# A graph-attention kernel: the attention loop's GpSimd work moved to DVE, PSUM emptied by ACT four banks at a time

### Which function is being tuned?

```python
# x: 4096 x 1024, adj: 4096 x 4096 of 0 and 1, H = 16 heads of DH = 64
seq = (x @ W_seq).reshape(N, H, DH)
score1 = jnp.einsum('nhd,d->hn', seq, a1)
score2 = jnp.einsum('nhd,d->hn', seq, a2)
scores = jax.nn.leaky_relu(score1[:, :, None] + score2[:, None, :], negative_slope=0.2)
scores = scores + (1.0 - adj)[None, :, :] * -65500.0
attn = jax.nn.softmax(scores, axis=-1)
hidden = jnp.einsum('hij,jhd->ihd', attn, seq).reshape(N, D_IN) @ W_out + b_out
y = layernorm(x + elu(hidden))
```

### What does the change do?

POOL does nothing in the loop any more, except the first head's chunks ahead of it. `combine` and `chunk` are DVE operations, put between the masks of the following block. ACT alone empties PSUM, four banks with one instruction. The compare buffer and `pos` become one ring of 8 slots (`state`), `neg` has 8 slots too, and PE multiplies the first two and the last two pairs of a block bank by bank. SP's program differs only in the semaphore that it waits for ahead of a stage load.

```diff
             def evacuate(g):
                 if not isinstance(g, int) or g > 0:
                     act.wait_ge(s.hid_stored, 2 * g * DMA)
+                for h in range(2):
+                    ks = slice(h * SIDE, (h + 1) * SIDE)
+                    act.wait_ge(s.bank_ready, 2 * g + h + 1)
+                    nc.scalar.activation(ev[:, ks, :, :].rearrange("p k b c -> p k (b c)"), ps[:, ks, 0:2 * V2],
+                                         ACT.Copy).then_inc(s.bank_free, 1)
...
+            def combine(step, g, head, part):
+                hl = ev.rearrange("p k b c -> p (k b) c")
+                if step == 0:
+                    dve.wait_ge(s.bank_free, 2 * (g + 2))
+                    nc.vector.tensor_tensor(hl[:, :, 0:V1], hl[:, :, 0:V1], hl[:, :, V1:V2], ALU.add)
...
+                    # 1: times the row factors, 128x1040; 2: sum of both sides, 128x520
+                    # 3: reciprocal, 4: scale, 128x8; 5: multiply, 6: fp16 copy, 128x512
...
+                elif step == 7:
+                    nc.vector.tensor_tensor(hid_part[1], ev[:, :, 0, 0:DH], hid_part[0], ALU.subtract)\
+                        .then_inc(s.hout_made, 1)
...
+            def chunk(step, c, head, part, par):
+                if step == 0:
+                    dve.wait_ge(s.rhs_made, c)
+                    dve.wait_ge(s.stage_loaded, (c - NB + 1) * 2 * DMA)
+                    nc.vector.tensor_scalar(vcol[:, :, :], col[:, :, :], ginv[:, bass.ds(head, 1)], None, ALU.mult)
...
+                    # for each of 2 sides: multiply 128x512, copy 128x8, fp16 copy and subtract 128x520
...
+            def beside(q, done, new):
+                if done is not None:
+                    if AHEAD <= q < AHEAD + 3:
+                        combine(q - AHEAD, *done)
+                    elif q == AHEAD + 3:
+                        combine(3, *done)
+                        combine(4, *done)
+                    elif AHEAD + 3 < q <= AHEAD + 6:
+                        combine(q - AHEAD + 1, *done)
+                if new is not None:
+                    if q == AHEAD + 6:
+                        chunk(0, *new)
+                    elif q == AHEAD + 7:
+                        chunk(1, *new)
+                        chunk(2, *new)
...
+                    step(g, hd + b // NB, b % NB, b % 2, (hd + n // NB, n % NB, n % 2),
+                         (g - 1, hd, m), (g + NB, hd + b // NB + 1, b % NB, par))
...
                     store_hidden(hd, b, g)
                     next_row(g, b % 2)
-                    sp.wait_ge(s.rhs_step, RS * (g + 5))
+                    wait_alone(sp, "sp", s.rhs_made, g + 5)
                     load_stage(hd + c // NB, c % NB)
```

More of the change, by code:

```diff
@@ L54, with released @@
 AHEAD = 3
[L55 to L60, removed]
+RING = 8
+SIDE = BLK // 2
+def released(q):
+    return max(q, 1)
 RS = 9
@@ L94, in build @@
         adjT = sb("adjT", [P, NT, N], U8, ph13)
-        s1 = sb("s1", [P, H, NT], F32, ph13)
+        row2 = sb("row2", [P, 2, H, NT], F32, ph13)
+        s1 = row2[:, 0, :, :]
         s2 = sb("s2", [P, H, NT], F32, ph13)
@@ L141, in build @@
         prod0_at = seq0_at + NT * DH
-        vcol0_at = prod0_at + 2 * CT * V1
+        vcol0_at = prod0_at + CT * V1
         seq0 = spare[:, seq0_at:prod0_at].rearrange("p (t d) -> p t d", d=DH)
[L144 to L148, removed]
+        prod0 = spare[:, prod0_at:vcol0_at].rearrange("p (t c) -> p t c", c=V1)
+        vcol0 = spare[:, vcol0_at:vcol0_at + 2 * CT].rearrange("p (t b) -> p t b", b=2)
+        hid_part = [ev.rearrange("p t b c -> p t (b c)").bitcast(F16)[
+            :, :, 2 * V1 + i * DH:2 * V1 + (i + 1) * DH] for i in range(2)]
         w_raw = adjT[:, NT - KT:NT, :].bitcast(F32)
@@ L358, in _, with first_chunk @@
                 .then_inc(s.stat_reduced, 1)
-            nc.gpsimd.sem_inc(s.rhs_step, RS)
+            nc.gpsimd.sem_inc(s.rhs_made, 1)
             pool.wait_ge(s.exp_made, 1)
             pool.wait_ge(s.ginv_made, 1)
[L366 to L375, removed]
+            def first_chunk(c):
+                pool.wait_ge(seq0_loaded[c], DMA)
+                ts = slice(c * CT, (c + 1) * CT)
+                rows, cols = seq0[:, ts, :], colB[:, 0, ts, :]
+                at = RS * (c - 1)
@@ L391, in chunk @@
+                    pool.wait_ge(s.rhs_step, n + 3)
+                    nc.gpsimd.tensor_tensor(rhs[:, 0, ts, br, V1:V2], vbuf[:, :, :],
+                                            rhs[:, 0, ts, br, 0:V1], ALU.subtract)\
                         .then_inc(s.rhs_step, 1)
                     pool.wait_ge(s.rhs_step, n + 4)
+                nc.gpsimd.sem_inc(s.rhs_made, 1)
             for c in range(1, NB):
[L395 to L424, removed]
+                first_chunk(c)
             pool.wait_ge(s.hid_stored, 2 * G * DMA)
@@ L505, in compare @@
             def compare(slot_row, head, j, slot, jj):
-                nc.scalar.activation(cmp[:, slot, jj, :].bitcast(I8), s1row[:, slot_row, :], ACT.Sign,
+                nc.scalar.activation(state[:, slot, jj, :].bitcast(I8), s1row[:, slot_row, :], ACT.Sign,
                                      scale=-1.0, bias=ns2[:, head, j:j + 1]).then_inc(s.cmp_act, 1)
@@ L512, in pairs @@
                         act.wait_ge(s1row_loaded[slot_row], row_loads(g, slot_row))
-                    if not (isinstance(g, int) and g == 0 and q < CMP_SLOTS):
-                        wait_alone(act, "act", s.pos_made, NQ * g + q - CMP_SLOTS + 1)
-                    compare(slot_row, head, 2 * q, q % CMP_SLOTS, 0)
+                    if q >= RING:
+                        wait_alone(act, "act", s.neg_used, (NQ - 3) * g + released(q - RING))
+                    elif not (isinstance(g, int) and g == 0):
+                        was = q - RING + NQ
+                        if was < NQ - 2:
+                            wait_alone(act, "act", s.neg_used, (NQ - 3) * (g - 1) + released(was))
+                        else:
+                            wait_alone(act, "act", s.bank_ready, 2 * g)
@@ L517, in pairs, with evacuate @@
+                    compare(slot_row, head, 2 * q, q % RING, 0)
                     if q % 2 == 0:
-                        compare(slot_row, head, 2 * q + 1, q % CMP_SLOTS, 1)
-            def evacuate(g, head, part):
+                        compare(slot_row, head, 2 * q + 1, q % RING, 1)
+            def evacuate(g):
                 if not isinstance(g, int) or g > 0:
                     act.wait_ge(s.hid_stored, 2 * g * DMA)
[L523 to L527, removed]
@@ L529, in _ @@
-            act.wait_ge(s.ginv_made, 2)
[L530 to L538, removed]
+                for h in range(2):
[3 more added lines that the diff above has]
+                                         ACT.Copy).then_inc(s.bank_free, 1)
@@ L539, in _ @@
+            act.wait_ge(s.ginv_made, 2)
+            pairs(0, 0, 0, [0, 1])
             act.wait_ge(s.s1_stored, DMA)
@@ L541, in _ @@
             act.wait_ge(s.expin_made, 4)
-            nc.scalar.activation(rowA[:, :, :], rowA[:, :, :], ACT.Exp).then_inc(s.exp_made, 1)
-            nc.scalar.activation(rowC[:, :, :], rowC[:, :, :], ACT.Exp).then_inc(s.exp_made, 1)
+            nc.scalar.activation(rowA, rowA, ACT.Exp).then_inc(s.exp_made, 1)
+            nc.scalar.activation(rowC, rowC, ACT.Exp).then_inc(s.exp_made, 1)
+            early, late = range(4), range(4, NQ)
             pairs(0, 0, 0, late)
             pairs(1, 0, 1, early)
-            act.wait_ge(s.exp_made, 3)
-            evacuate(0, 0, 0)
+            evacuate(0)
             with act.Fori(0, H - 1) as hd:
@@ L698, in compare @@
                     dve.wait_ge(s1row_loaded[row], row_loads(g, row))
-                if not (isinstance(g, int) and g == 0 and q < CMP_SLOTS):
-                    dve.wait_ge(s.pos_made, NQ * g + q - CMP_SLOTS + 1)
-                nc.vector.tensor_scalar(cmp[:, q % CMP_SLOTS, 1, :], s1row[:, row, :],
+                if q >= RING:
+                    dve.wait_ge(s.neg_used, (NQ - 3) * g + released(q - RING))
+                elif not (isinstance(g, int) and g == 0):
+                    was = q - RING + NQ
+                    if was < NQ - 2:
+                        dve.wait_ge(s.neg_used, (NQ - 3) * (g - 1) + released(was))
+                    else:
+                        dve.wait_ge(s.bank_ready, 2 * g)
+                nc.vector.tensor_scalar(state[:, q % RING, 1, :], s1row[:, row, :],
                                         ns2[:, head, 2 * q + 1:2 * q + 2], MASK_ONE,
@@ L713, in make_pos @@
                 dve.wait_ge(s.cmp_act, 3 * NQ // 2 * g + 3 * (q // 2) + 2 + q % 2)
-                last = LAST_USE[q]
-                start = isinstance(g, int) and g == 0
-                if not (start and last < 0):
-                    dve.wait_ge(s.neg_made, NQ * g + last + 1)
-                if last == -1:
-                    if not start:
-                        dve.wait_ge(s.bank_ready, BLK * g)
-                elif not (start and last < 0):
```

(192 more changed lines are left out.)

90 lines of the change are left out of this document (46 added, 44 removed).

### Where does the old version spend its time?

The page is one execution under the profiler, slowest core; times in us unless marked ns, Lnnn a source line. Parts: engine busy times, 40 slices in busy tenths (PEclk is TensorE's granted clock), DMA queues, the critical chain, the costliest instruction groups (busy, mean ns, idle before and its releaser), DMA issues.

```text
span 3037.8 us, 100641 instructions
## 1 busy us (share of the span) xinstructions
PE 2708.4 (89%) x37132; PEld 2284.4 (75%) x37132; DVE 2732.1 (90%) x4153; ACT 2152.1 (71%) x2416; POOL 1131.4 (37%) x945
## 2 busy tenths in 40 slices
PE   7999996888888898889888888988898888999998
PEld 4555555888888888888888888888888888964443
DVE  6887779999999999999999999999999999976666
ACT  6666656878787787878787888878787788942222
POOL 2331005454354544444543545444445445110000
PEclk9999999999999999999999999999999999999999
DMA  7776651111112111111111121111111111155554
GB/s 213 203 186 166 144 133 46 39 30 28 30 28 43 29 29 29 29 40 32 30 28 30 29 43 29 29 29 29 44 28 30 28 30 34 27 145 158 147 152 131
DMA packets 327321, 205.63 MB, mean 68 GB/s; under 512 B 288528, under 2 KB 289040, under 8 KB 322960
## 3 DMA queue, kind: packets, MB, share of 16 engines
q1 hardware_dynamic: 306192, 127.21, 18.1%
q0 software_dynamic: 7040, 41.95, 6.8%
q10 hardware_dynamic: 13824, 33.56, 2.8%
HBM read 164.13 MB, written 55.31 MB: 72 GB/s over the span
## 4 chain that ended last, share of the span: by engine, by line
issue 33%; PE 29%; DVE 26%; ACT 8%; DVEq 2%; DMA 2%; ACTq 1%; POOL 0%; SPq 0%; POOLq 0%
PE ps L922 20%; DVE pos L725 8%; DVE cmp L701 8%; ACT cmp L506 7%; DVE neg L735 3%; DVE mix L755 3%; PE ps L856 2%; PE ps L858 2%; PE ps L857 2%; ACT mix L525 1%; PE ps L869 1%; DMA adj_in<-in_adj 1%; DMA a_row<-in_L_gnn_a 1%; DVE prod L612 1%; DVE s L615 1%
## 5 line engine op out<-in xcount | busy, mean ns | idle before, releaser
L506 ACT ACTIVATE cmp<-s1row,s 128x1024 int8<-128x1024 f32 x1536 | 1646.4, 1146 | 306.3 <-DVE pos L725 269.0
L922 PE MATMUL ps<-rhs,pos 128*128 128x130 f16 x16384 | 1226.4, 221 | 165.5 <-DVE mix L755 88.5
L922 PE MATMUL ps<-rhs,neg 128*128 128x130 f16 x16384 | 1227.1, 221 | 111.7 <-DVE neg L735 111.4
L922 PEld LDWEIGHTS ps<-rhs,pos 128*128 128x128 fp8e4 x16384 | 1005.9, 98 | 194.5 <-issue 186.1
L922 PEld LDWEIGHTS ps<-rhs,neg 128*128 128x128 fp8e4 x16384 | 1013.8, 98 | 136.7 <-issue 134.8
L725 DVE TENSOR_TENSOR pos<-adjT,cmp 128x1024 uint16<-128x1024 uint16 x1024 | 869.5, 853 | 22.0 <-ACT cmp L506 9.7
L735 DVE TENSOR_TENSOR neg<-adjT,pos 128x1024 uint16<-128x1024 uint16 x1024 | 785.6, 772 | 0.0
L701 DVE TENSOR_SCALAR cmp<-s1row,s 128x1024 uint8<-128x1024 f32 x512 | 472.6, 923 | 36.9 <-issue 36.9
L401 POOL TENSOR_TENSOR mix<-mix 128x512 f32<-128x512 f32 x64 | 70.1, 1095 | 647.9 <-DVE mix L755 647.9
L382 POOL TENSOR_TENSOR vbuf<-stage,vcol 128x512 f32<-128x512 f32 x120 | 288.6, 2405 | 9.4
L376 POOL TENSOR_TENSOR vcol<-col,ginv 128x16 f32<-128x16 f32 x60 | 83.8, 1397 | 458.1 <-DMA col<-col_d 458.0
(11 more groups left out here) (88 smaller groups left out, 2041.8 us busy)
## 6 DMA issues: line engine op xcount, KB each, us to landing
adj_in<-in_adj POOLq DMA_DIRECT2D x32, 1024.0 KB, 9.4
s1row<-s_d SPq DMA_DIRECT2D x63, 512.0 KB, 4.5
xin<-in_x SPq DMA_DIRECT2D x32, 512.0 KB, 9.1
seq_d<-seq_o ACTq DMA_DIRECT2D x64, 256.0 KB, 4.0
hid_d<-mix SPq DMA_DIRECT2D x128, 128.0 KB, 2.7
xres<-in_x SPq DMA_DIRECT2D x32, 512.0 KB, 5.0
out<-ybuf ACTq DMA_DIRECT2D x32, 512.0 KB, 5.1
stage<-seq_d SPq DMA_DIRECT2D x60, 256.0 KB, 4.4
```

The costliest lines, as they stand in the source:

```text
L506: nc.scalar.activation(cmp[:, slot, jj, :].bitcast(I8), s1row[:, slot_row, :], ACT.Sign, scale=-1.0, bias=ns2[:, head, j:j + 1]).then_inc( ...
L922: return nc.tensor.matmul(ps[:, k, br * V2:(br + 1) * V2], m[:, sl, jj, k * P:(k + 1) * P].bitcast(F8), rhs[:, par, j, br, :], start=start ...
```

### How fast was the old version?

| what | us |
| --- | --- |
| time, median of 3 runs | 3040.6 (3039.5 to 3048.0) |
| span of the profiled execution | 3037.8 |
| PE busy | 2708.4 |
| DVE busy | 2732.1 |
| ACT busy | 2152.1 |
| POOL busy | 1131.4 |
| DVE `pos` (AND, 1024 of them) | 869.5, mean 0.853 |
| DVE `neg` (XOR, 1024) | 785.6, mean 0.772 |
| DVE compare (512) | 472.6, mean 0.923 |
| ACT compare (1536) | 1646.4, mean 1.146 |
| ACT from PSUM, one bank (512) | 140.8, mean 0.382 |
| POOL idle ahead of a chunk's first operation (60) | 458.0, until `col` had landed |
| 16 matmuls of one mask tile, start to start | 0.91 (1504.86 and 1505.77) |

### What was expected?

DVE was taken to bound the attention loop. Blocks of 33.4 + 7.3 + 1.9 = 42.6 us, 8.1 us more, gave 59 x 8.1 = 478, less some 10, on 3040.6: about 3505 us, range 3400 to 3570.

### Did it help?

Slower: a run takes 16.5% more time than it did.

The changed kernel takes 3545.2 us (median; 3538.8 to 3551.3) against 3040.2 us before on the same chip: ratio 1.165, 95% interval 1.163 to 1.168, so it is 505 us slower. The profiled execution has a span of 3541.0 us.

The account below looks back on a forecast made before the run.

Parts of the forecast that it names:

- The main cause: Between combine's last step and chunk's first on DVE: inherited wait for the column load, about 7.3 us in 59 blocks.
- DVE's own work: Attention loop, per block: masks 24.6 us, combine 4.9, chunk 3.6, short waits 0.3; together 33.4 us.
- The gain behind it: DVE's masks with POOL idle: AND and XOR 0.60 us apart, compare 0.67, against means 0.85, 0.77 and 0.92.
- The wait at a block's end: After a block's last masks: PE, ACT's emptying and two compares take 7.3 us, DVE has 5.4 us of work; 1.9 us idle.
- the block: One attention-loop block: 33.4 + 7.3 + 1.9 = 42.6 us, 8.1 us more than before.
- The other side: Whole kernel: input landed when DVE asks, ACT far enough ahead, 1.1 us a block gained, about 2970 us; chance of faster 0.04.

Follow-up runs that it names:

- the kernel with nearly all waits taken away: Against the changed kernel: SP's chunk load ahead of its store, ACT six pairs ahead, combine's steps 0 to 5 one pair later; 3006.8 us, ratio 0.988.

### Why was the prediction right?

The forecast was 3505 us (range 3400 to 3570), slower; 3545 us were measured.

- **The main cause.** DVE, the engine that bounds the loop, was handed a wait that GpSimd used to bear. SyncE issues the load of the next chunk's input behind the store of the block's output, and DVE makes that output and asks for that input in consecutive instructions, in the middle of the masks. The forecast took 7.3 us for it, from GpSimd's 7.4 us in the trace of before, in 59 blocks; the trace showed 435.2 us in 59 waits, 7.4 us each. With SyncE's load put ahead of its store alone, the wait was gone and the kernel took 3181 us: 364 of the 505 us came back.
- **DVE's own work: 33.4 us a block expected.** It comes out at 33.2 us in the kernel with nearly all waits taken away, from 34.1 us a block; by the distances of starts in that kernel's trace, the masks take 24.6 us of a block, the output 5.0 and the next chunk's input 3.4, where the forecast had 24.6, 4.9 and 3.6. The gain behind it is real: with GpSimd idle in the loop AND fell from 0.853 to 0.689 us, XOR from 0.772 to 0.685, the compare from 0.923 to 0.749, which makes 16 x 0.164 + 16 x 0.087 + 8 x 0.174 = 5.4 us a block. The moved work ate up most of it.
- **The wait at a block's end: 1.9 us expected, 2.0 us measured, and the closeness is in part luck.** The mechanism was as told: ACT waits for the banks with two compares still to do. Letting ACT make six pairs of the next block ahead, not four, took 76 us off (3181 to 3105 us). But the terms given, 3.6 us of matmuls, 1.2 us to empty the banks and 2.1 us for two compares, add up to 6.9 us and not to the 7.3 us used; less DVE's 5.4 us of work they make 1.5 us, and at a block's end with TensorE at its full clock DVE did stand idle for 0.56 + 0.83 = 1.4 us. The average was (73.0 + 53.0)/63 = 2.0 us because in 20 of the 64 blocks the clock fell to its 1.2 GHz level, where the last matmuls took 5.3 instead of 3.6 us and DVE waited up to 1.6 us longer. The forecast had no term for the clock.
- **What was mis-sized: the block, 42.6 us forecast and 43.1 measured.** The step was to add up a block from the distances of starts and waits alone. It left out 26.5 us in 13 stops ("issue", up to 2.2 us each) at the loop's jumps back, 0.4 us a block; 59 x 0.5 = 30 of the 40 us by which the forecast was low. Another 4 us are rounding: 3040.6 + 468 is 3508.6. The rest was not taken apart. The kernel before has such stops too (36.9 us), inside its measured 34.5 us, so comparing a measured block with a summed one favoured the new kernel.
- **The other side, about 2970 us** if the input has landed in time and ACT runs ahead far enough. With both arranged, and the first reader of ACT's output one pair of masks later on DVE, the kernel took 3007 us, 1.2% faster than before. The condition was named rightly, as far as it went: with the load and ACT's lead alone the kernel took 3105 us, still 2.2% slower than before. With the load alone it took 3181 us, 4.5% slower: the waits between DVE and ACT at the block's end, 202 us there, are more than the move of work gains.

The early load brought back 364 us and not the 435 us of the wait, and the traces put the reason in TensorE's clock. DVE's wait for the emptied banks rose from 53 to 133 us, and 124 of these 133 us lie in 51 blocks in which the granted clock was at its 1.2 GHz level for 2.6 us or more of the last 64 matmuls (20 such blocks in the changed kernel). Still open is why it fell so much oftener: TensorE had mostly stood idle for 2.95 us just before, longer than in the changed kernel (2.8 us or less), but in two blocks it stayed at full speed after as long an idle time, and no run changed that idle time alone.

### What carries over to other kernels?

Work moved to another engine takes its waits along. Before moving it, look at the idle time in front of its instructions on the old engine and at who ended it: on GpSimd, which had 0% of the chain that ended last, 458 us of waiting cost nothing; on DVE 435 us of it cost 364. Then read the program of the engine that issues the DMAs in order: a load that needs nothing from a store should stand ahead of it, and a large transfer should stand behind a small urgent one.

On an engine that works in order, put the first use of something far behind what makes it ready: one pair of masks more between ACT's emptying and its first reader was worth 98 us, two pairs of compares ahead 76 us. Such room also takes the sting out of a low clock: the block ends were then still slow in 37 of 64 blocks, but DVE's wait for them was down from 137 to 19 us.

### What was not expected of the hardware?

- An 8 KB load landed after 2.8 us instead of 4.2 when a 512 KB load stood behind it on SyncE's queue instead of ahead. The order of the two was worth 1.4 us by that, on top of the 0.7 us of issue time (one run).
- In the kernel with the early load TensorE stood idle for 2.95 us ahead of the last 64 matmuls of 53 blocks. In 51 of them its granted clock was at the 1.2 GHz level for 2.6 us or more of these matmuls, and they took 4.9 to 6.5 us; in two it stayed at the 2.4 GHz level, and they took 3.6.
- In the kernel before, an XOR of DVE's that started during an operation of GpSimd's was held up for most of the other's length. The timelines of that kernel, DVE first and GpSimd second:

```profile
1513.13 0.68 DVE L735 TENSOR_TENSOR neg<-adjT,pos 128x1024 uint16<-128x1024 uint16 x1
...
1514.76 1.62 DVE L735 TENSOR_TENSOR neg<-adjT,pos 128x1024 uint16<-128x1024 uint16 x1
```

```profile
1514.57 1.27 POOL L389 TENSOR_TENSOR rhs<-vbuf,rhs 128x520 f32 x1 [0.26 <-POOL rhs L387]
```

  The XOR that started 0.19 us into GpSimd's subtraction took 1.62 us instead of 0.68, and ended 0.54 us after it did. The Trainium skill, "SBUF — State Buffer", section "SBUF: two separate sides", says that DVE and GpSimd share a pair of ports that one of them locks for a whole instruction, that a DVE operation with two inputs in SBUF contends for it with a GpSimd operation that reads SBUF, and that the one that starts second blocks. The trace agrees with that rule: the XOR ended 0.54 us after GpSimd's operation, a little under the 0.68 us that it takes alone, and with GpSimd idle in the loop the mean XOR fell from 0.772 to 0.685 us.
